# Second-convolution weight sums and splits moved behind the groups of layer 0

## The diff under test

The sums and splits that stood behind the groups 0 to 4 and in the two rounds after them now all stand behind the last round of the loop, first those of k=0 and then those of k=1. On ACT, the high parts stand behind the last ReLU of the loop. The operations are the same ones. The pair sums on POOL and the order of the loads on SP are as before, as are all waits.

```diff
-            LATE = {0: [("add", 0, n) for n in (0, 1, 2, 3)] + [("split", 0, "1"), ("split", 0, "-1")],
-                    1: [("add", 0, n) for n in (4, 5, 6)],
-                    2: [("split", 0, "2"), ("split", 0, "-2")],
-                    3: [("split", 0, "h"), ("split", 1, "0"), ("split", 1, "inf")],
-                    4: [("add", 1, n) for n in (0, 1, 2, 3)],
-                    NG: [("add", 1, n) for n in (4, 5, 6)] + [("split", 1, "1"), ("split", 1, "-1")],
-                    NG + 1: [("split", 1, name) for name in ("2", "-2", "h")]}
-            LATE_HIGH = [range(EARLY, EARLY + 4), range(EARLY + 4, EARLY + 7), (), (), range(EARLY + 7, SPLITS)]
+            def turn(k):
+                names = [] if k == 0 else ["0", "inf"]
+                return [("split", k, name) for name in names] + [("add", k, n) for n in (0, 1, 2, 3)] + \
+                    [("split", k, "1"), ("split", k, "-1")] + [("add", k, n) for n in (4, 5, 6)] + \
+                    [("split", k, name) for name in ("2", "-2", "h")]
+
+            LATE = {NG + 1: turn(0) + turn(1)}
...
                     for i in range(NG * 2):
                         g, k = divmod(i, 2)
-                        if k == 0:
-                            for n in LATE_HIGH[g]:
-                                high(n)
                         act.wait_ge(pe_agg2, i + 1)
...
                                              ACT.Relu, scale=rw[:, g:g + 1]).then_inc(relu2, 1)
+                    for i in range(EARLY, SPLITS):
+                        high(i)
```

## The computation

```python
# layer 0, on the first 25 nodes of each of 16 graphs, D = 256, hidden 512
h = relu(layernorm(x))
for g, idx in enumerate(GROUPS):                     # 5 groups of 25, 9, 7, 6, 6 nodes
    A = norm(adj[:, idx][:, :, idx] + I)
    t = relu(A @ (h[:, idx] @ W1[g]) + b1[g])
    fused[:, idx] += softmax(fusion_w)[g] * relu(A @ (t @ W2[g]) + b2[g])
x = x + fused
# layer 1, on all 1024 nodes; the part that the moved weights serve
h = relu(layernorm(x))
c = relu(bn1(conv1d(h.T, conv1_w, 1 tap)))
c = bn2(conv1d(c, conv2_w, 17 taps))                 # second convolution
x_conv = relu(c + h.T).T
...                                                  # message passing, then a GRU-like gate
```

## The kernel as it stood

| what | value |
|---|---|
| median of 3 runs | 2226.01 us (2226.0 to 2228.2) |
| profiled execution, own time | 2224.98 us |
| its span | 2223.2 us |
| PE, DVE, ACT, POOL busy | 95%, 74%, 39%, 26% of the span |
| mean granted PE clock | 0.98 |
| layer 0 with the weights (0 to 116.25 us) | 5% of the span |

### Its profile

How to read it: one execution, slowest core, us unless ns; L and a number is a source line. 1 busy time by engine, 2 the same in 40 slices (tenths; PEclk the granted TensorE clock), 3 DMA queues, 4 the chain that set the end, 5 groups by cost and what they waited for, 6 DMA issues and landing times.

```text
span 2223.2 us, 35009 instructions
## 1 busy us (share of the span) xinstructions
PE 2122.9 (95%) x13541; PEld 1353.0 (61%) x13652; DVE 1641.6 (74%) x3205; ACT 858.1 (39%) x1470; POOL 584.2 (26%) x491
## 2 busy tenths in 40 slices
PE   6549999999999999999999999999999999999998
PEld 5426575665757566574756657475665747566664
DVE  5766776888677687877768687776868777676863
ACT  3314343443434343443433344343433434343331
POOL 3204131232314133231313223131322313132230
PEclk9769999999999999999999999999999999999999
DMA  6112021221203122120312112030211203021020
GB/s 209 56 47 68 20 91 44 63 72 29 91 15 96 39 67 67 29 96 10 99 35 72 62 30 95 10 103 31 81 53 38 87 25 95 24 86 48 29 68 29
DMA packets 68765, 133.82 MB, mean 60 GB/s; under 512 B 8438, under 2 KB 12150, under 8 KB 68598
## 3 DMA queue, kind: packets, MB, share of 16 engines
q1 hardware_dynamic: 65958, 128.96, 18.6%
q10 hardware_dynamic: 2640, 2.62, 0.4%
HBM read 114.32 MB, written 17.24 MB: 59 GB/s over the span
## 4 chain that ended last, share of the span: by engine, by line
PE 81%; ACT 4%; DVE 4%; issue 2%; POOL 2%; another core or an unknown queue 1%; ACTq 0%; DVEq 0%
PE ps L1413 36%; PE ps L1575 23%; PE ps L1513 15%; PE ps L1470 4%; POOL a_lo L875 2%; PE ps L1498 1%; ACT a_hi L948 1%; ACT E L939 1%; DVE E L1292 1%; PE ps L1439 1%; ACT LT L933 1%; PE ps L1426 1%; DVE mix L1119 1%; DVE E L1290 1%
## 5 line engine op out<-in xcount | busy, mean ns | idle before, releaser
L1575 PE MATMUL ps<-seq_hi,w_hi 128*128 128x256 f16 x2048 | 559.6, 273 | 20.7 <-DVE seq_lo L1155 13.1
L1575 PE MATMUL ps<-seq_lo,w_hi 128*128 128x256 f16 x2048 | 558.6, 273 | 0.0
L1575 PE MATMUL ps<-seq_hi,w_lo 128*128 128x256 f16 x2048 | 558.6, 273 | 0.0
L875 POOL TENSOR_TENSOR a_lo<-E,a_hi 128x512 f16<-128x512 f32 x256 | 315.9, 1236 | 611.7 <-ACT a_hi L948 611.7
L1206 DVE SCALAR_TENSOR_TENSOR E<-E,adj 128x512 f32<-128x512 f32 x256 | 204.6, 809 | 278.1 <-ACT E L939 278.1
L939 ACT ACTIVATE E<-ps,nsq 128x512 f32<-128x512 f32 x256 | 175.9, 687 | 438.3 <-POOL a_lo L875 205.2
L1575 PEld LDWEIGHTS ps<-seq_lo,w_hi 128*128 128x128 f16 x2048 | 200.3, 98 | 67.2
L1575 PEld LDWEIGHTS ps<-seq_hi,w_hi 128*128 128x128 f16 x2048 | 199.5, 97 | 55.2 <-DVE seq_lo L1155 8.3
L1575 PEld LDWEIGHTS ps<-seq_hi,w_lo 128*128 128x128 f16 x2048 | 199.4, 97 | 26.0
L882 POOL TENSOR_TENSOR a_hi<-h_hi,a_lo 128x512 f32<-128x512 f16 x32 | 46.6, 1475 | 602.0 <-ACT a_lo L1015 602.0
L869 POOL TENSOR_TENSOR m_lo<-mf,m_hi 128x256 f16<-128x256 f32 x128 | 122.5, 970 | 299.2 <-ACT m_hi L926 297.9
(11 more groups left out here) (190 smaller groups left out, 3726.3 us busy)
## 6 DMA issues: line engine op xcount, KB each, us to landing
adj<-in_adj_t SPq DMA_DIRECT2D x256, 256.0 KB, 2.7
xrow<-in_x SPq DMA_DIRECT2D x16, 512.0 KB
tr<-in_x SPq DMA_DIRECT2D x32, 256.0 KB, 3.0
out<-c2f SPq DMA_DIRECT2D x32, 256.0 KB, 2.4
out<-tr SPq DMA_DIRECT2D x32, 256.0 KB, 2.3
xrow<-in_x SPq DMA_DIRECT2D x16, 484.0 KB
c2f<-in_x SPq DMA_DIRECT2D x32, 242.0 KB
w_raw<-in_weights SPq DMA_DIRECT2D x8, 512.0 KB, 4.6
```

The source lines that it names most:

```text
L875: nc.gpsimd.tensor_tensor(a_lo[:, j % T], E[:, j % 2], a_hi[:, j % T], ALU.subtract).then_inc(pool_alo, 1)
L1575: ins = nc.tensor.matmul(ps[:, bank, at:at + V], w[:, col:col + P], v[:, k, row, shift:shift + V], start=(first_one and i == 0), stop=(las ...
```

## Expected

A serial chain over several engines bounds it: TensorE-bound layer 0 to 84 us, k=0 to 98, then 4.3 + 9.5 + 14.2 to 126.5, 11 us later than 115.3; plus half a microsecond, 2237.5 us, range 2233 to 2243.

## On the chip

Run time stayed within half a per cent, up by 0.47%.

| | before | after |
|---|---|---|
| median | 2226.01 us (6 runs, 2224.68 to 2228.2) | 2236.62 us (6 runs, 2234.97 to 2237.19) |
| span of the profiled execution | 2223.2 us | 2235.4 us |
| DVE in the second half of layer 0: loop start, first statistics of layer 1 | 55.27, 116.29 us | 56.36, 127.36 us |

The ratio of after to before is 1.0047, 95% interval 1.0036 to 1.0058: the kernel is 10.6 us slower. From the first statistics on DVE to the end of the span, the two traces need 2106.9 us (2223.2 - 116.29) and 2108.0 us (2235.4 - 127.36). So of the 12.2 us between the two spans, 1.1 us lie ahead of the loop's start, 10.0 us between that and the first statistics, and 1.1 us behind them.

The account below looks back on a forecast made before the run.

Parts of the forecast that it names:

- The end of layer 0: Layer 0 freed of weight work: bound by TensorE, ending at 82 us, with ReLU and the last addition 84 us.
- Twelve operations for k=0: VectorE's weight work right after layer 0 ends: twelve operations for k=0, 14.2 us, reaching 98 us.
- The same for k=1: VectorE's last link of the weight chain, after GpSimd's pair sums: twelve operations, 14.2 us, ending at 126.5 us.
- The load between them: Reload of the buffer k=0 releases, before GpSimd's sums: 4.3 us, plus half a microsecond for sharing queues with three others.
- The four pair sums: GpSimd's sums for k=1, between the load and VectorE's last twelve operations: 9.5 us, as before the change.
- The step from the last split to layer 1: After VectorE's last weight operation: layer 1 starts 1 us later, as read from the kernel before.
- The store and reload of the new rows: Now beside the weights; claimed to have been hardly exposed before the change.
- The strongest counter-case: Layer 0 closes groups faster than TensorE rows say, and layer 1's start gains from a higher TensorE clock: about 2229 us.

## Afterwards

### Why the prediction was right

The forecast was 2237.5 us, slower, and 2236.62 us was measured.

**The main cause.** The change makes the kernel 10.6 us slower because VectorE waits longer: from the loop over the groups to the first statistics of layer 1, the time grew from 61.0 to 71.0 us at nearly the same busy time (46.7 and 47.5 us). The weights come in two halves of the input channels, k=0 and k=1, and those of k=1 reuse the raw and sum buffers of k=0. So a chain of a load, four pair sums on GpSimd and the last twelve VectorE operations starts only at the end of k=0's work, which moved from 83.8 to 97.3 us. Its waits, 4.58 us for the load and 8.68 us for GpSimd, now have no layer-0 work to lie beside, and 9.6 us of gaps in layer 0 (4.4 us before) aren't filled with weight work. The wait for GpSimd was 8.68 us before too; what was added is the wait for the load, which work of layer 0 and two splits had covered, and 5.2 us of gaps. Putting k=0's operations back between the groups, with k=1 left behind, gave 2221.0 us, faster than the 2226.0 us before. Cutting GpSimd's sums for k=1 to 8 of 1024 columns, which leaves the rest of them out, gave 2227.7 us; doing that and giving k=1's raw blocks their own buffers, with all VectorE work still behind layer 0, gave 2222.2 us. The own buffers alone, with whole pair sums, gave 2230.3 us: the waits were gone, but VectorE and GpSimd then worked at once and VectorE lost 8.5 us by it. So it is the waits that cost, not the place of the work as such.

**Point by point** (the forecast first, then what the trace after the change shows).
- The end of layer 0 was forecast at 84 us, by TensorE's work without holes: 83.3 us, of which 1.1 us came from a loop that started later in that execution, so counted from the loop's start it was 1.8 us shorter than forecast. The bound by TensorE held: it was busy for 28.0 of the 28.1 us from 53.3 us, at a granted clock of 1.00, 2.4 GHz.
- Twelve operations for k=0 in 14.2 us: 14.1 us (83.25 to 97.3). The same for k=1: 14.1 us (112.95 to 127.0).
- The load between them was priced at 4.3 us with half a microsecond added: it took 6.8 us. This term was mis-sized by 2 us. The last raw block was asked for at 97.4 us, 3.1 us after the third, which landed only at 100.8 us, and it took 6.6 us to land. Before, it was asked for 12 us after the third, when that had long landed, and took 4.1 us. That the last load was held up by those ahead of it is read from these times; no run tested it.
- The four pair sums were priced at 9.5 us: 8.8 us. The step from the last split to layer 1 was taken as 1.0 us: 0.3 us. These two make up for most of the load.
- The terms of the sum (84 us, then 14.2 + 4.3 + 9.5 + 14.2) add up to 126.2 us for the end of the weight work, not to the 126.5 us that the prediction gives. Layer 0 was forecast 1.8 us too long, the pair sums and the step 0.7 us each, and the load 2 us too short, so the errors cancel in good part: the mechanism was right, but that the forecast came within 1 us is partly luck.
- The store and reload of the new rows were said to have been hardly exposed; nothing was given back there but the 0.7 us of the step just named.
- The strongest counter-case was a layer 0 that closes faster than the TensorE rows say together with a faster start of layer 1, for about 2229 us. Layer 0 was faster by the 1.8 us named above, and layer 1 did not start faster. After the change and 55.7 us of idle time, TensorE's granted clock is 0.50 where layer 1 begins, 1.2 GHz, and the first products of its first convolution (eleven in either trace) took 4.9 us in place of 4.3; from the first statistics to the end the kernel needs 2108.0 us where it needed 2106.9. With the small pair sums and own raw blocks TensorE idled 42.3 us, against 19.1 us before, and that stretch took 2104.2 us. So only 1.1 us of the difference between the two traces lies where the clock could make it, and over all six traces of this kernel and its variants the stretch varies by 4 us without following the idle time.

**What stays open.** Whether the 9.6 us of gaps in layer 0 can be filled wholly with weight work, without slowing TensorE's pipeline, was not tried.

### What to carry to other kernels

Work that hides in the gaps of a pipeline should be placed by what it releases: here the part that frees buffers for a load and another engine (k=0) belongs early, between the groups, and the part at the end of the chain (k=1) can stand behind. The price of moving such work is read from the chain that starts when its buffers come free, not from its busy time, which hardly changed (46.7 and 47.5 us). And a wait that a buffer removes isn't all gain when the two engines then work at once: the overlap must be priced from a row in which they do.

### What was not expected of the hardware

VectorE and GpSimd, adding side by side, each became slow. With buffers of its own for k=1, GpSimd's sums ran beside VectorE's: a VectorE sum of 128x1024 f32 took 3.25 to 3.37 us where it takes 1.22 us alone, and a GpSimd sum 3.2 to 3.3 us where two together take 4.75 us alone. VectorE's four slow operations started at 89.18, 92.47, 95.86 and 99.02 us, and GpSimd's at 88.30, 91.42, 94.82 and 98.1 us: they look as if they took turns, each for a whole instruction. Three lines of that trace:

```profile
91.42 3.32 POOL L331 TENSOR_TENSOR w_tmp<-W 128x1024 f32<-128x1024 f32 x1
94.82 3.20 POOL L331 TENSOR_TENSOR w_tmp<-w_tmp 128x1024 f32<-128x1024 f32 x1
95.86 3.25 DVE L426 SCALAR_TENSOR_TENSOR w_raw<-w_raw 128x1024 f32<-128x1024 f32 x1
```

GpSimd's sums of only 8 columns show the other side of it: with the loads waiting as after the change, two took 0.36 us with VectorE idle, and with own buffers, 2.17 us beside VectorE, about a VectorE operation each. The first of these two readings:

```profile
103.26 0.36 POOL L332 TENSOR_TENSOR w_tmp<-w_raw 128x8 f32<-128x8 f32 x2 [44.80 <-DMA w_raw<-in_weights]
```

All of these read two operands from SBUF. The Trainium skill, "SBUF — State Buffer", section "Who interferes with whom", says that a VectorE instruction with two SBUF inputs contends with a GpSimd instruction that reads SBUF, over a shared read interface; the trace agrees, with these numbers. In the kernels before and after the change the pair sums of k=1 ran while VectorE waited, but for 0.9 us at their start before and 0.2 us after, so this has hardly a part in the measured difference.
